# Attention scores from two-part fp32r operands in 64-row halves, issued in side-by-side pairs

### What does this kernel compute?

```python
# x: (4, 1024, 128) float32
x = x + 0.5 * ffn(layernorm(x), w_gate, w_up, w_down)   # 128 -> 384 -> 128, silu gate
x = x + attn(layernorm(x), Wq, Wk, Wv, memory, memory_norm, memory_weight)
x = x + 0.5 * ffn(layernorm(x), w_gate, w_up, w_down)

# attn: 16 query heads, 8 key/value heads (2 query heads share one), head size 8
scores = einsum('bsnd,btnd->bnst', q4, k4) / sqrt(8)
a_dot  = einsum('bnst,btnd->bsnd', softmax(scores, axis=-1), v4)
a_mem  = (elu(q) @ memory) / (elu(q) @ memory_norm)
out    = a_dot * (1 - w) + a_mem * w                    # w = sigmoid(memory_weight)
```

### Which lines change?

Each q and k is split into two fp32r parts instead of three bf16 ones, so a score needs 4 products of parts x 8 = 32 rows, plus constant rows and the three rows of the maximum. The two query heads of a pair lie in the two 64-row halves of the operand (rows 0 to 35 and 64 to 99). The order of the four blocks of a step becomes head 0 and head 1 of the first 512 columns, then head 0 and head 1 of the second, and TensorE issues two score products, then two maximum products. The k operand is loaded once for each half.

```diff
-PARTS = 3
+PARTS = 2
+MPARTS = 3
 QROWS = PARTS * PARTS * DH
-MAXROW = 96
+MAXROW = QROWS + 1
+HALF = P // GROUP
...
-        q_op = sb("q_op", [P, SLOTS, GROUP, S], bf16)
-        k_op = sb("k_op", [P, SLOTS, S], bf16)
+        q_op = sb("q_op", [P, SLOTS, S], f32r)
+        k_op = sb("k_op", [P, SLOTS, S], f32r)
...
+        def quarter(q):
+            return q % GROUP, q // GROUP
...
             def proj_second(pair, h):
                 act.wait_ge(q_min, at(2, pair, h + 1))
                 act.activation(q_exp[:, :], q_neg[:, :], ACT.Exp).then_inc(q_expd, 1)
-                act.wait_ge(q_res, at(2, pair, h + 1))
-                act.activation(q_p[:, h, 1, :], q_r[:, :], ACT.Copy).then_inc(q2_done, 1)
-                act.wait_ge(k_res, at(2, pair, h + 1))
-                act.activation(k_p[:, h, 1, :], k_r[:, :], ACT.Copy).then_inc(k2_done, 1)
...
-                dve.tensor_tensor(q_p[:, h, 2, :], q_r[:, :], q_p[:, h, 1, :], ALU.subtract).then_inc(q3_done, 1)
-                dve.tensor_tensor(k_p[:, h, 2, :], k_r[:, :], k_p[:, h, 1, :], ALU.subtract).then_inc(k3_done, 1)
...
-                g, half = q // 2, q % 2
-                mm(a_b[idx % 3][:, :], q_op[0:MAXROW, slot, g, P * st:P * st + P],
-                   k_op[0:MAXROW, slot, 512 * half:512 * half + 512], start=True, stop=True).then_inc(a_ready, 1)
+                g, half = quarter(q)
+                rows = slice(HALF * g, HALF * g + MAXROW)
+                mm(a_b[idx % 3][:, :], q_op[rows, slot, P * st:P * st + P],
+                   k_op[rows, slot, 512 * half:512 * half + 512], start=True, stop=True).then_inc(a_ready, 1)
...
-                g, half = q // 2, q % 2
-                mm(t_b[idx % 3][:, :], k_op[0:MAXROW + PARTS, u, P * i:P * i + P],
-                   q_op[0:MAXROW + PARTS, u, g, 512 * half:512 * half + 512], start=True, stop=True
+                g, half = quarter(q)
+                rows = slice(HALF * g, HALF * g + MAXROW + MPARTS)
+                mm(t_b[idx % 3][:, :], k_op[rows, u, P * i:P * i + P],
+                   q_op[rows, u, 512 * half:512 * half + 512], start=True, stop=True
                    ).then_inc(t_ready, 1)
...
-                        for q in range(2 * GROUP):
-                            scores(J, u, i, q)
+                        for half in range(2):
+                            for q in (2 * half, 2 * half + 1):
+                                scores(J, u, i, q)
                             if not (last and u + n >= SLOTS):
-                                max_scores(it, u, J, n, st, q)
+                                for q in (2 * half, 2 * half + 1):
+                                    max_scores(it, u, J, n, st, q)
```

More of the change, by code:

```diff
@@ L32 @@
 PAIRS = B * HEADS_KV
-PARTS = 3
+PARTS = 2
+MPARTS = 3
 QROWS = PARTS * PARTS * DH
-MAXROW = 96
-ZROW = QROWS // 32 * 32
+MAXROW = QROWS + 1
+HALF = P // GROUP
 SLOTS = 4
@@ L45 @@
 VPAD = 32
-MCOLS = GROUP * PARTS * TILES
+MCOLS = GROUP * MPARTS * TILES
 def build(nc, x, wq, wk, wv, memory, memory_norm, memory_weight, wg_t, wu_t, wd_t, out):
-    f32, bf16, i32 = mybir.dt.float32, mybir.dt.bfloat16, mybir.dt.int32
+    f32, bf16, i32, f32r = mybir.dt.float32, mybir.dt.bfloat16, mybir.dt.int32, mybir.dt.float32r
     ALU, ACT, AX = mybir.AluOpType, mybir.ActivationFunctionType, mybir.AxisListType
-    q_spill = nc.dram_tensor("q_spill", [PAIRS * GROUP * DH, PARTS, S], bf16, kind="Internal").ap()
-    k_spill = nc.dram_tensor("k_spill", [PAIRS * DH, PARTS, S], bf16, kind="Internal").ap()
+    q_spill = nc.dram_tensor("q_spill", [PAIRS * GROUP * DH, PARTS, S], f32, kind="Internal").ap()
+    k_spill = nc.dram_tensor("k_spill", [PAIRS * DH, PARTS, S], f32, kind="Internal").ap()
     x_rows = x.rearrange("b (t p) d -> p (b t) d", p=P)
@@ L100, in build @@
         xn_t = sb("xn_t", [P, CH])
-        q_p = sb("q_p", [P, 2, PARTS, CH], bf16)
-        k_p = sb("k_p", [KV, 2, PARTS, CH], bf16)
-        q_r, k_r = sb("q_r", [P, CH]), sb("k_r", [KV, CH])
+        q_p = sb("q_p", [P, 2, PARTS, CH])
+        k_p = sb("k_p", [KV, 2, PARTS, CH])
         q_neg, q_exp, q_elu = sb("q_neg", [P, CH]), sb("q_exp", [P, CH]), sb("q_elu", [P, CH])
@@ L114, in build @@
         m_neg, m_res = sb("m_neg", [P, GROUP, TILES]), sb("m_res", [P, GROUP, TILES])
-        m_parts = sb("m_parts", [P, 2, PARTS, GROUP, TILES], bf16)
-        m_rows = sb("m_rows", [MCOLS, 2, P], bf16)
+        m_parts = sb("m_parts", [P, 2, GROUP, MPARTS, TILES], bf16)
+        m_rows = sb("m_rows", [MCOLS, 2, P])
         probs = sb("probs", [P, 2, 2 * GROUP, 512])
@@ L149, in build @@
         q_ps, k_ps, v_ps, v_sb = sem("q_ps"), sem("k_ps"), sem("v_ps"), sem("v_sb")
-        q1_done, q_res, q2_done, q3_done = sem("q1_done"), sem("q_res"), sem("q2_done"), sem("q3_done")
-        k1_done, k_res, k2_done, k3_done = sem("k1_done"), sem("k_res"), sem("k2_done"), sem("k3_done")
+        q1_done, q2_done, k1_done, k2_done = sem("q1_done"), sem("q2_done"), sem("k1_done"), sem("k2_done")
         q_min, q_expd, q_elud, am_ps = sem("q_min"), sem("q_expd"), sem("q_elud"), sem("am_ps")
@@ L164, in build @@
         AHEAD_CHUNK = {0: (0, 0), 1: (0, 1), 3: (1, 0)}
-        LOADS = GROUP + PARTS
+        LOADS = GROUP + GROUP * PARTS
         block = ctx.enter_context(nc.Block())
@@ L251, in load_pair @@
                     v = q_spill[bass.ds(J * (GROUP * DH) + g * DH, DH), :, :]
-                    sp.dma_start(q_op[0:QROWS, slot, g, :],
+                    sp.dma_start(q_op[HALF * g:HALF * g + QROWS, slot, :].bitcast(f32),
                                  bass.AP(v.tensor, v.offset, [[0, PARTS], [S, R], [1, S]])).then_inc(loaded[slot], 16)
[L254 to L258, removed]
+                    for a in range(PARTS):
+                        v = k_spill[bass.ds(J * DH, DH), a, :]
+                        sp.dma_start(k_op[HALF * g + R * a:HALF * g + R * a + R, slot, :].bitcast(f32),
+                                     bass.AP(v.tensor, v.offset, [[PARTS * S, DH], [0, PARTS], [1, S]])
+                                     ).then_inc(loaded[slot], 16)
             def spill(pair, h):
-                sp.wait_ge(q3_done, at(2, pair, h + 1))
+                sp.wait_ge(q2_done, at(2, pair, h + 1))
                 sp.dma_start(q_spill[bass.ds(pair * P, P), :, h * CH:(h + 1) * CH],
                              q_p[:, h, :, :]).then_inc(spilled[h], 16)
-                sp.wait_ge(k3_done, at(2, pair, h + 1))
+                sp.wait_ge(k2_done, at(2, pair, h + 1))
                 sp.dma_start(k_spill[bass.ds(pair * KV, KV), :, h * CH:(h + 1) * CH],
@@ L293, in _ @@
                 if c == CHUNKS - 2:
-                    sp.wait_ge(op_set, 3)
+                    sp.wait_ge(op_set, 2)
                     for h in range(2):
@@ L306, in m_to_operand @@
                 sp.wait_ge(m_sb, at(1, K, 1))
-                sp.dma_start(q_op[MAXROW:MAXROW + PARTS, slot, :, :].rearrange("a g (t p) -> a (g t) p", p=P),
-                             m_rows[:, par, :]).then_inc(m_in, 16)
+                for g in range(GROUP):
+                    sp.dma_start(q_op[HALF * g + MAXROW:HALF * g + MAXROW + MPARTS, slot, :].bitcast(f32)
+                                 .rearrange("a (t p) -> a t p", p=P),
+                                 m_rows[MPARTS * TILES * g:MPARTS * TILES * (g + 1), par, :]).then_inc(m_in, 16)
             m_to_operand(0, 0, 0)
@@ L340, in constant_rows @@
             def constant_rows():
-                pool.memset(q_op[:, :, :, :], 0.0).then_inc(op_set, 1)
+                pool.memset(q_op[:, :, :].bitcast(f32), 0.0).then_inc(op_set, 1)
+                pool.memset(k_op[:, :, :].bitcast(f32), 1.0).then_inc(op_set, 1)
                 pool.wait_ge(op_set, 2)
-                pool.memset(k_op[MAXROW:P, :, :], 1.0).then_inc(op_set, 1)
-                pool.wait_ge(op_set, 3)
             for h in range(2):
@@ L409, in split_max @@
                 wait_alone(pool, m_split, at(5, K, 1))
-                pool.tensor_copy(m_parts[:, par, 0, :, :], m_neg[:, :, :]).then_inc(m_split, 1)
+                pool.tensor_copy(m_parts[:, par, :, 0, :], m_neg[:, :, :]).then_inc(m_split, 1)
                 wait_alone(pool, m_split, at(5, K, 2))
-                pool.tensor_tensor(m_res[:, :, :], m_neg[:, :, :], m_parts[:, par, 0, :, :],
+                pool.tensor_tensor(m_res[:, :, :], m_neg[:, :, :], m_parts[:, par, :, 0, :],
                                    ALU.subtract).then_inc(m_split, 1)
                 wait_alone(pool, m_split, at(5, K, 3))
-                pool.tensor_copy(m_parts[:, par, 1, :, :], m_res[:, :, :]).then_inc(m_split, 1)
+                pool.tensor_copy(m_parts[:, par, :, 1, :], m_res[:, :, :]).then_inc(m_split, 1)
                 wait_alone(pool, m_split, at(5, K, 4))
-                pool.tensor_tensor(m_parts[:, par, 2, :, :], m_res[:, :, :], m_parts[:, par, 1, :, :],
+                pool.tensor_tensor(m_parts[:, par, :, 2, :], m_res[:, :, :], m_parts[:, par, :, 1, :],
```

(42 more changed lines are left out.)

### Where does the old version spend its time?

One profiled execution on the slowest core, in us unless ns is written; L12 is line 12 of the kernel. 1 busy time (PEld: TensorE's weight loads), 2 busy tenths in 40 slices (PEclk: granted clock), 3 DMA queues, 4 the chain that ended last, 5 costly groups with the idle time before them and its releaser, 6 DMA issues.

```text
span 978.9 us, 18148 instructions
## 1 busy us (share of the span) xinstructions
PE 953.3 (97%) x5212; PEld 361.5 (37%) x5212; DVE 794.0 (81%) x1493; ACT 660.0 (67%) x1363; POOL 159.9 (16%) x496
## 2 busy tenths in 40 slices
PE   6999989999999999999999999999999999998998
PEld 4666643333333333333333333333333333232565
DVE  5788799888888888888888888888888888871565
ACT  3565534777777777777777777777777777778442
POOL 7243320111111111111111111111111112111130
PEclk8999987999999999999999999999999999999999
DMA  3213220000000000000000000000000000000011
GB/s 95 68 47 109 68 66 20 19 20 20 20 20 20 20 19 19 19 20 24 22 23 22 19 19 19 19 19 19 19 19 19 19 19 20 1 2 1 22 32 33
DMA packets 28661, 26.78 MB, mean 27 GB/s; under 512 B 4048, under 2 KB 21712, under 8 KB 28624
## 3 DMA queue, kind: packets, MB, share of 16 engines
q1 hardware_dynamic: 27936, 25.73, 8.5%
q10 hardware_dynamic: 688, 0.59, 0.2%
HBM read 19.10 MB, written 6.82 MB: 26 GB/s over the span
## 4 chain that ended last, share of the span: by engine, by line
PE 90%; ACT 4%; DVE 4%; issue 1%; POOL 1%; DMA 0%; ACTq 0%; DVEq 0%
PE bank L943 26%; PE bank L931 24%; PE bank L899 22%; PE bank L850 4%; PE bank L839 3%; PE bank L840 3%; PE bank L963 2%; DVE mx L738 2%; ACT x_hat L497 1%; ACT probs L595 1%; PE bank L828 1%; PE bank L875 1%; PE bank L864 1%; PE bank L952 1%; PE bank L867 1%
## 5 line engine op out<-in xcount | busy, mean ns | idle before, releaser
L738 DVE TENSOR_REDUCE mx<-bank 128x1 f32<-128x512 f32 x1024 | 635.3, 683 | 96.8 <-PE bank L899 92.9
L595 ACT ACTIVATE probs<-bank 128x512 f32<-128x512 f32 x1024 | 535.0, 602 | 178.7 <-PE bank L931 178.5
L899 PE MATMUL bank<-k_op,q_op 96*128 96x512 bf16 x1024 | 393.7, 387 | 3.5 <-DVE mx L738 3.5
L931 PE MATMUL bank<-q_op,k_op 99*128 99x512 bf16 x1024 | 387.4, 382 | 3.4 <-ACT probs L595 3.4
L943 PE MATMUL bank<-probs,v 128*32 128x512 f32 x2048 | 272.7, 605 | 0.1
L931 PEld LDWEIGHTS bank<-q_op,k_op 99*128 99x128 bf16 x1024 | 99.2, 98 | 266.4 <-ACT probs L595 162.2
L899 PEld LDWEIGHTS bank<-k_op,q_op 96*128 96x128 bf16 x1024 | 100.3, 98 | 117.5 <-DVE mx L738 55.5
L651 DVE SCALAR_TENSOR_TENSOR gated<-th,bank 128x512 f32<-128x512 f32 x48 | 34.9, 728 | 51.4 <-ACT th L523 51.1
L943 PEld LDWEIGHTS bank<-probs,v 128*32 128x32 f32 x2048 | 40.3, 108 | 91.5 <-ACT probs L595 89.0
L523 ACT ACTIVATE th<-bank 128x512 f32<-128x512 f32 x48 | 28.6, 595 | 47.3 <-PE bank L840 47.1
L430 POOL TENSOR_TENSOR r_mix<-r_sum,omw 128x16 f32<-128x16 f32 x32 | 7.1, 223 | 300.3 <-DVE r_sum L768 300.3
(11 more groups left out here) (90 smaller groups left out, 485.1 us busy)
## 6 DMA issues: line engine op xcount, KB each, us to landing
q_op<-q_spill SPq DMA_DIRECT2D x64, 144.0 KB
k_op<-k_spill SPq DMA_DIRECT2D x96, 48.0 KB
q_spill<-q_p SPq DMA_DIRECT2D x8, 384.0 KB, 2.9
x_n<-x SPq DMA_DIRECT2D x8, 256.0 KB, 2.9
x_r<-x SPq DMA_DIRECT2D x8, 256.0 KB, 3.3
out<-out_c SPq DMA_DIRECT2D x8, 256.0 KB, 2.3
k_spill<-k_p SPq DMA_DIRECT2D x8, 192.0 KB, 3.2
q_op<-m_rows SPq DMA_DIRECT2D x32, 12.0 KB
```

Of the source, the lines that this page charges most:

```text
L595: act.activation(probs[:, i % 2, q, :], t_b[(4 * i + q) % 3][:, :], ACT.Exp, scale=SM_SCALE).then_inc(p_ready, 1)
L738: dve.tensor_reduce(mx[:, par, q // 2, st, q % 2:q % 2 + 1], a_b[n % 3][:, :], AX.X, ALU.max).then_inc(a_used, 1)
L899: mm(a_b[idx % 3][:, :], q_op[0:MAXROW, slot, g, P * st:P * st + P], k_op[0:MAXROW, slot, 512 * half:512 * half + 512], start=True, stop=T ...
L931: mm(t_b[idx % 3][:, :], k_op[0:MAXROW + PARTS, u, P * i:P * i + P], q_op[0:MAXROW + PARTS, u, g, 512 * half:512 * half + 512], start=True ...
```

### How fast was the old version?

| What | us |
|---|---|
| median of 3 runs (lowest, highest) | 982.08 (981.74, 982.34) |
| span of the profiled execution | 978.9 |
| TensorE matmuls busy (PE) | 953.3 (97%) |
| VectorE busy (DVE) | 794.0 (81%) |
| ScalarE busy (ACT) | 660.0 (67%) |
| share of the last chain of waits on PE | 90% |

### What happened to the run time?

New time over old: 1.0721, so slower.

| | before | after |
|---|---|---|
| median, us (lowest, highest) | 981.97 (981.74, 982.34) | 1062.96 (1046.88, 1072.78) |
| span of the profiled execution, us | 978.9 | 1066.2 |
| mean granted clock of TensorE in it | 0.986 | 0.902 |
| PE / DVE / ACT busy in it | 97% / 81% / 67% | 94% / 73% / 61% |

The kernel became slower: the ratio to the time before is 1.0721, 95% interval 1.0663 to 1.0779, from the two executions within 1.5% of the fastest, since the four spend different times at the lower TensorE clock (span and mean clock: 1045.1 us at 0.931, 1056.0 at 0.916, 1066.2 at 0.902, 1070.9 at 0.898).

The account below looks back on a forecast made before the run. TensorE bounded the attention; relieved to 2.0 us a step, it would leave VectorE (2.53) and a program-order loop, 2.64 expected. 0.21 times 256 steps is 54 us, plus 3 in phase 1: 982 - 57 = 925 us, range 895 to 985.

Parts of the forecast that it names:

- halves side by side: In an attention step on TensorE, eight products take about four slots of 0.22 plus 0.10, near 1.0 instead of 1.85 us.
- The sum: Whole kernel: 0.21 us less in each of 256 attention steps, 54 us, plus 3 us in phase 1; 982 - 57 = 925.
- the feared price of the longer loads: Attention products: float32 weight loads of 196 ns against 98; two a slot make 0.39 instead of 0.22 us unless they overlap.
- a loop on the three banks: Attention step: fourth maximum waits for its step's first reduction; then 0.22, 1.00, 0.32, about 0.4 and 0.62, some 2.6 to 2.7 us.
- 3 us had been forecast for phase 1: Phase 1 loses two ScalarE and two VectorE operations a chunk, mostly hidden; counted as 3 us less.
- The rival that was named for slower: Attention: no overlap of halves, longer load each product, 3.56 us a step, 0.71 more, near 1164 us; slower overall 0.17.

### Why was the prediction wrong?

Forecast were 925 us, 895 to 985, on the ground that halves side by side relieve TensorE and bring a step of the attention from 2.85 to 2.64 us. The kernel took 1062.96 us, 1.0721 times the time before (1.0663 to 1.0779).

**The main cause: TensorE ran at 1.2 GHz for about 209 us instead of 27.** The sum counted every step at full clock and had no term for it. The granted clock fell before the attention in both kernels; with whole-array bf16 products it was back in 20 us, with products in half of the rows only after 106 us, and it fell again in the last pairs, from 879 us. A step of the attention was 4.59 us at 1.2 GHz and 2.94 at 2.4 GHz, so each us at the lower clock loses 1 - 2.94/4.59 = 0.36 us: 182 us more of it is 65 of the 87 us by which the span of the profiled execution grew. In the fastest execution, with 144 us at 1.2 GHz, the same price makes 42 of 66. The four executions of the change agree: from 0.931 to 0.898 of mean clock, 144 to 218 us at 1.2 GHz, the span grew by 25.8 us, 0.35 us each. Runs that changed the clock show it too. With 14 dense float32 products before the attention and small ones near the end, the kernel did 12 us more work and took 1033.45 us, 1020.56 in the execution with a clock of 0.980. In its profiled execution (clock 0.959) it spent 85 us at 1.2 GHz instead of 209: 124 us less at 0.36 are 45, less the 12 of the added products 33, and the span fell by 31. Moving the value products by half a step made it 1313.13 us, putting them before the fourth score 1405.34, at mean clocks of 0.659 and 0.570. That the half-row products have a part in the low clock is shown by the run with the halves undone and fp32r and order kept, products over 96 and 99 rows: the clock was back after 27 us and stayed up through the attention, 0.983 in the mean. The kernel before, timed beside each of these runs, stayed between 980 and 983.2 us.

The Trainium skill, "TensorE: Matmul & The Clock Gate", section "What's actually happening", says that the throttled clock is the default and that activity releases it. The trace agrees with the two levels that the section names, 1.2 and 2.4 GHz. It adds a case in which the clock did not rise: with the value products before the fourth score TensorE was recorded as busy for 1187 of 1200 us, and the clock stayed at 0.50 throughout.

**The second cause: the step at full clock was forecast at 2.64 us and took 2.94, over the 2.85 of before.** It was right that the halves run side by side: two products took 0.24 us, their two weight loads together 0.19, so the feared price of the longer loads did not come. It was also right that program order closes a loop on the three banks. The loop was mis-sized. Its terms as written add up to 2.56, not to the 2.6 to 2.7 that the forecast made of them, and two of them were too small: it counted 0.22 us from the last maximum to the value products and 0.62 + 0.4 from a first maximum to the fourth one, and they took 0.42 (508.20 to 508.62) and 1.18 (507.02 to 508.20). A second loop of the same length was missed: the fourth score starts 1.18 us after the first, when its exponential has left the bank, then come 0.76 to the value products and 0.99 for them: 2.93. Before the change the fourth score came 1.3 us after the first by itself, six slots of 0.22, so the wait cost nothing; making the products faster uncovered it. Putting the alternating order back left the step at 2.93. With the value products put between the third and the fourth score, inside the wait, a step at full clock fell to 2.75, and the chain of waits then went through a reduction. At 1.402 instead of 1.452 VectorE instructions per us, the 32 pairs at full clock would take about 27 us longer than before (34 instructions a pair, 32 of them the large reductions: 24.3 against 23.4 us).

65 and 27 are 92 us; the attention began about 5 us earlier (first score product at 153.7 instead of 158.5 us; 3 us had been forecast for phase 1), which leaves the 87 measured. Against the forecast, and not against the kernel before, the step weighs more than the clock: 0.30 us over the forecast in 256 steps are 77 us. So the forecast of a faster kernel would have failed at full clock too: about 1005 us is the estimate for the change with only the 27 us at 1.2 GHz that the kernel before has, by the line through the four executions.

**The rival that was named for slower fell.** It had the halves not overlapping and each weight load in the open, 1164 us. With fp32r kept and the halves undone, a step took 3.17 us against 2.94 with them: the overlap is real and worth 0.23 us. That run also prices fp32r: on the whole array, at a mean clock of 0.983, the kernel took 1059.59 us, so the fp32r products, with this order, cost about 0.32 us a step against bf16, and the halves only earned most of it back.

What stays open is why the clock of these half-array products rises at one time in one execution and at another in the next, and what in the place of the value products decides it. No run held the clock at 1.00 from the first step of the attention on with the change as it is, so the 1005 us were not measured.

### What carries over to other kernels?

Read the granted clock beside the busy share, above all in the stretches with little TensorE work around the part that is changed: a change that makes each product use less of the array can lose there what it wins in the middle, and in this kernel a TensorE recorded as busy did not bring the clock back. Before halving a product's time, write down every wait in program order that the old, slower products hid; with three banks in rotation the fourth product waits for the reader of the first, whatever the first three cost.

### What did the runs show of the hardware that was not expected?

- Products over 33 and 36 rows in alternating halves kept TensorE busy in the records and still left it at 1.2 GHz: for 106 us from the lead-in on, and for some 1200 us with the value products before the fourth score. With products over 96 and 99 rows in their places it was back after 20 us in bf16 and 27 in fp32r.
- A product of 512 columns in fp32r took 0.24 us at full clock, on the whole array as well as two at a time in the halves; in bf16 0.22. Its weight load took 0.18 to 0.19 us against 0.10, and two of them in different halves took 0.19 together.
- Products of the second head were started ahead of an earlier maximum product of the first: with the order score, maximum, score, maximum, two scores began within 0.01 us at 602.40, and the two maxima only at 602.74 and 602.75, though the first of them stands before the second score in program order.
- From the last maximum product to the value products 0.42 us passed with the halves (508.20 to 508.62), against 0.31 with whole-array bf16 products (604.15 to 604.46 before the change). With the halves undone and fp32r kept it was 0.41 (504.98 to 505.39), so the longer gap goes with fp32r and not with the halves. The Trainium skill, "TensorEngine Tiling (Array Packing)", section "Key Properties", says that a change of tiling mode drains TensorE, for which these gaps show no price, and that tiles can load weights and multiply in parallel, with which the 0.24 us for two products and 0.19 for two loads agree.
